# First attention weight loaded in halves on two queues, idle products ahead of it, and a new order of the work in a fused decoder layer

### What is the reference?

```python
def attn(x):                       # "a": causal self-attention, 16 heads of 16
    q, k, v = split_heads(x @ W_qkv.T)
    q, k = rms_norm(rope_a(q)), rms_norm(rope_a(k))
    return softmax(causal(q @ k.T / 4)) @ v @ W_o.T

def xattn(q, kv, seg):             # "b": latent cross attention, 16 heads of 128
    kv_c, q_c = kv @ W_kvc, q @ W_dq                       # 64 and 96 features
    q_nope, q_rope = q_c @ W_uq, rope_b(q_c @ W_qr)
    k_nope, v, k_rope = kv_c @ W_uk, kv_c @ W_uv, rope_b(kv_c @ W_kr)
    s = (q_nope @ k_nope.T + q_rope @ k_rope.T) / sqrt(192)
    s = where((k_id <= seg) & (k_id >= seg - 8), s, -1e30)
    return softmax(s) @ v @ W_xo

def ffn(x):                        # "c", "f", "d": 16 experts, top 4, capacity 128
    w, e = top_k(softmax(x @ gate_w.T), 4); w = w / w.sum()
    y = scatter_add(w * ((silu(xg @ w_gate[e]) * (xg @ w_up[e])) @ w_down[e]))
    return y + (silu(x @ sw_gate) * (x @ sw_up)) @ sw_down     # shared expert

x = layernorm(x + attn(x))
x = layernorm(x + xattn(x, ctx, seg))
y = layernorm(x + ffn(x))
```

### Which lines change?

The query and key columns of the first weight (512 KB) come in two halves, one on SyncE's queue and one on ScalarE's; its value columns (256 KB) come by a transfer and semaphore of their own. TensorE runs 20 bf16 products of 128 columns whose results nobody reads before its first projection, and 12 more behind `a_project_v(0)`. The PSUM banks are dealt out anew, and the waits for banks with them. The fill, the loop and the tail have another order on every engine, in the transfers too. `multiply_wqk` no longer waits for the rotary embedding, and the input of `empty_row` counts on `const_in`, so that readers wait for 8 transfers. Cut, with the rest of the bank table, the fill and the tail left out:

```diff
-        bk_qk = bank[0]
-        bk_v = bank[2]
...
+        bk_qk = bank[6]
+        bk_v = bank[1]
...
-        bk_tr = [bank[4], bank[6]]
-        bk_sa = [bank[4], bank[7], bank[5], bank[6]]
-        bk_ql = [bank[5], bank[5]]
-        bk_qx = [bank[7], bank[6]]
-        bk_sb = [bank[3], bank[6], bank[5], bank[2]]
-        bk_pt = [bank[0], bank[5], bank[4], bank[4]]
-        bk_bv = [bank[3], bank[4]]
...
+        bk_tr = [bank[7], bank[0]]
+        bk_sa = [bank[1], bank[5], bank[0], bank[4]]
+        bk_ql = [bank[0], bank[6]]
+        bk_qx = [bank[2], bank[7]]
+        bk_sb = [bank[5], bank[4], bank[6], bank[1]]
+        bk_pt = [bank[0], bank[5], bank[5], bank[1]]
+        bk_bv = [bank[4], bank[7]]
...
             load_xT(0)
-            load(wqkv, "wqkvT", wqkv_in)
+            qkv = io["wqkvT"].rearrange(chunked, p=P)
+            eng.dma_start(wqkv[:, 0, 0:2 * CM], qkv[:, 0, 0:2 * CM]).then_inc(wqkv_in, 16)
+            eng.dma_start(wqkv[:, :, 2 * CM:3 * CM], qkv[:, :, 2 * CM:3 * CM]).then_inc(wv_in, 16)
...
+            load_ctx(0)
+            load_seg(0)
+            load_x(0)
             load_key_weights()
-            load_ctx(0)
+            load_xT(1)
             load_value_weights()
             load_out_weights()
-            load_xT(1)
-            load_seg(0)
+            load_xT(2)
             load_latent_weights()
-            load_xT(2)
...
             with eng.Fori(5, 16) as i:
                 load_xT(i)
                 load_x(i - 1)
+                swap_latents(i - 2)
+                keep_input(i - 4)
+                load_seg(i - 1)
                 load_ctx(i - 1)
-                swap_latents(i - 2)
-                load_seg(i - 1)
-                keep_input(i - 4)
                 store_rows(i - 4)
...
             load_slots(14)
             load_slots(15)
-            load_gate_up(15)
+            load_sum(0, 4)
+            load_sum(0, 5)
             load_sum(0, 3)
-            load_sum(0, 4)
+            load_sum(0, 6)
             load_sum(0, 1)
-            load_sum(0, 5)
-            load_sum(0, 2)
             load_sum(0, 0)
             load_sum(1, 0)
+            load_sum(1, 1)
+            load_sum(1, 4)
+            load_sum(1, 2)
+            load_sum(0, 2)
+            load_sum(1, 6)
             load_sum(1, 5)
-            load_sum(1, 1)
             load_sum(1, 3)
-            load_sum(1, 2)
-            load_sum(1, 4)
-            store_out(0)
-            load_sum(0, 6)
             load_sum(0, 7)
             load_sum(1, 7)
+            store_out(0)
...
                     eng.wait_ge(const_a_in, 16 * 3)
                 eng.wait_ge(a_qk, t + 1)
                 if not isinstance(t, int):
-                    eng.wait_ge(b_score, 4 * t - 6)
+                    eng.wait_ge(b_attT, 2 * t - 4)
+                    eng.wait_ge(c_slot, t - 3)
                 for s in range(2):
                     for g in range(4):
                         heads = qk_pad[:, H * s + 4 * g:H * s + 4 * g + 4, :].rearrange("p h d -> p (h d)")
@@ -664,7 +666,7 @@
                     eng.wait_ge(a_kT, t + 1)
                     eng.wait_ge(a_v, t + 1)
                     if not isinstance(t, int):
-                        eng.wait_ge(b_score, 4 * t - 5)
+                        eng.wait_ge(b_score, 4 * t - 4)
                 for j in range(4):
                     rows = slice(VW * j, VW * j + VW)
                     mm = eng.matmul(bk_sa[j][:, P * g:P * g + P], kT[rows, g, :], qT[rows, g, :],
@@ -674,8 +676,6 @@
             def a_values(t):
 
                 eng.wait_ge(a_masked, 4 * t + 4)
-                if not isinstance(t, int):
-                    eng.wait_ge(b_pT, 4 * t - 5)
                 for g in range(4):
                     for j in range(4):
                         mm = eng.matmul(bk_av[VW * j:VW * j + VW, P * g:P * g + P], v_a[:, 4 * g + j, :],
@@ -684,16 +684,12 @@
 
             def a_turn_raw(t):
                 eng.wait_ge(a_raw, t + 1)
-                if not isinstance(t, int):
-                    eng.wait_ge(b_rot, 2 * t)
                 for g in range(4):
                     mm = turn(bk_raw[:, P * g:P * g + P], att_raw[:, g, :])
                 mm.then_inc(a_raw_turned, 1)
 
             def a_turn_out(t):
                 eng.wait_ge(a_att, t + 1)
-                if not isinstance(t, int):
-                    eng.wait_ge(b_attT, 2 * t - 3)
                 for c in range(CC):
                     mm = turn(bk_at[:, P * c:P * c + P], att_a[:, P * c:P * c + P])
                 mm.then_inc(a_attT_psum, 1)
@@ -732,9 +728,7 @@
             def b_queries_latent(t, half):
                 eng.wait_ge(b_qc, t + 1)
                 if half == 0 and not isinstance(t, int):
-                    eng.wait_ge(b_pT, 4 * t - 2)
-                if half == 1 and not isinstance(t, int):
-                    eng.wait_ge(b_nope, 2 * t + 1)
+                    eng.wait_ge(b_pT, 4 * t - 3)
                 for j in range(4):
                     pair = slice(P * (4 * half + j), P * (4 * half + j) + P)
                     mm = eng.matmul(bk_ql[half][:, P * j:P * j + P], wqk[:, pair], qcT[:, :], start=True, stop=True)
@@ -752,6 +746,8 @@
                 eng.wait_ge(b_keys, t + 1)
                 eng.wait_ge(kv_turned, 16 * 4 * (t + 1))
                 eng.wait_ge(b_rope, t + 1)
+                if not isinstance(t, int):
+                    eng.wait_ge(b_attT, 2 * t - 1)
                 for i in range(4):
                     for part in range(4):
                         for j in range(4):
@@ -766,9 +762,11 @@
             def b_turn(t, g):
                 eng.wait_ge(b_weights, 4 * t + g + 1)
                 if g == 0 and not isinstance(t, int):
-                    eng.wait_ge(chain_a_rope, 2 * t + 7)
-                if g == 1 and not isinstance(t, int):
                     eng.wait_ge(a_exp, 4 * t + 12)
+                if g == 2 and not isinstance(t, int):
+                    eng.wait_ge(b_pT, 4 * t + 2)
+                if g == 3 and not isinstance(t, int):
+                    eng.wait_ge(a_v, t + 4)
                 for j in range(4):
                     mm = turn(bk_pt[g][:, P * j:P * j + P], prob_b[:, 4 * g + j, :])
                 mm.then_inc(b_pT_psum, 1)
@@ -776,6 +774,8 @@
             def b_values(t, half):
 
                 eng.wait_ge(b_pT, 4 * t + 2 + 2 * half)
+                if half == 1 and not isinstance(t, int):
+                    eng.wait_ge(b_rot, 2 * t + 4)
                 for odd in range(2):
                     heads = prob_bT[:, 8 * half + 4 * odd:8 * half + 4 * odd + 4, :]
                     mm = eng.matmul(bk_bv[half][KVC * odd:KVC * odd + KVC, :].rearrange("p (j q) -> p j q", q=P),
@@ -786,8 +786,6 @@
                 eng.wait_ge(b_attT, 2 * t + half + 1)
                 if isinstance(t, int) and t == 0 and half == 0:
                     eng.wait_ge(wvo_sb, 4)
-                if half == 0 and not isinstance(t, int):
-                    eng.wait_ge(b_v, t + 2)
                 for i in range(4):
                     mm = eng.matmul(bk_bo[:, 0:CM], att_bT[:, 4 * half + i, :], wvo[:, 2 * i + half, :],
                                     start=half == 0 and i == 0, stop=half == 1 and i == 3)
@@ -804,6 +802,8 @@
                 if isinstance(t, int) and t == 0:
                     eng.wait_ge(wlatent_in, 16 * 5)
                 eng.wait_ge(c_xT, t + 1)
+                if not isinstance(t, int):
+                    eng.wait_ge(chain_a_rope, 2 * t + 9)
                 for c in range(CC):
                     mm = eng.matmul(bk_rout[:, 0:E], x2T[:, c, :], wgate[:, c, :], start=c == 0, stop=c == CC - 1)
...
                 at(eng, c_slot, t)
+                if not isinstance(t, int):
+                    eng.wait_ge(b_nope, 2 * t + 5)
                 eng.matmul(bk_rank[:, 0:E], earlier[:, :], chosen_bf[:, :], start=True, stop=False)
...
-            eng.wait_ge(wqkv_in, 16)
+            def keep_warm(n):
+
+                for _ in range(n):
+                    eng.matmul(bk_lat[:, 0:P], ones_bf[:, :], ones_bf[:, :], start=True, stop=True)
+
+            eng.wait_ge(dve_setup, 4)
+            keep_warm(20)
+            eng.wait_ge(wqkv_in, 16 * 2)
             a_project(0)
+            eng.wait_ge(wv_in, 16)
             a_project_v(0)
+            keep_warm(12)
+            multiply_wqk()
             eng.wait_ge(chain_a_rope, 1)
-            multiply_wqk()
-            eng.wait_ge(wqk_sb, 2)
+            a_project(1)
             a_turn(0)
-            multiply_wvo(0)
-            eng.wait_ge(wvo_sb, 1)
             a_scores(0, 0)
             a_scores(0, 1)
             a_scores(0, 2)
             a_scores(0, 3)
-            a_project(1)
-            eng.wait_ge(a_exp, 4)
+            multiply_wvo(0)
             multiply_wvo(1)
             a_project_v(1)
+            a_values(0)
             multiply_wvo(2)
-            a_values(0)
             a_turn_raw(0)
+            multiply_wvo(3)
```

(270 more changed lines are left out.)

621 lines of the change are left out of this document (298 added, 323 removed).

### Where does the old version spend its time?

How to read it: one execution, slowest core, us unless ns; L and a number is a source line. 1 busy time by engine, 2 the same in 40 slices (tenths; PEclk the granted TensorE clock), 3 DMA queues, 4 the chain that set the end, 5 groups by cost and what they waited for, 6 DMA issues and landing times. The chain is left out here.

```text
span 562.9 us, 16507 instructions
## 1 busy us (share of the span) xinstructions
PE 522.0 (93%) x5456; PEld 400.0 (71%) x5456; DVE 386.6 (69%) x1465; ACT 310.3 (55%) x1012; POOL 323.5 (57%) x390
## 2 busy tenths in 40 slices
PE   3889999999999999999999999999999999999950
PEld 1657687778887778878887777888776557666530
DVE  2046868897787979788797979778687542444283
ACT  1333857576584858567484857568466323322233
POOL 2566357776676858567676857666024531444344
PEclk9699999999999999999999999999999999999985
DMA  9805621111111111011101101010411037876573
GB/s 250 243 19 151 176 81 44 60 44 59 42 53 53 34 30 42 17 42 26 38 23 28 42 9 42 20 49 16 134 28 60 11 110 214 188 180 121 136 225 115
DMA packets 61603, 45.83 MB, mean 81 GB/s; under 512 B 16631, under 2 KB 60163, under 8 KB 61569
## 3 DMA queue, kind: packets, MB, share of 16 engines
q1 hardware_dynamic: 54608, 40.20, 24.9%
q0 software_dynamic: 5376, 4.36, 4.3%
q10 hardware_dynamic: 1584, 0.84, 0.6%
HBM read 29.08 MB, written 19.83 MB: 87 GB/s over the span
## 5 line engine op out<-in xcount | busy, mean ns | idle before, releaser
L1338 ACT ACTIVATE prob_b<-score_b,negmax_b 128x128 f32<-128x128 f32 x256 | 99.3, 397 | 80.8 <-DVE negmax_b L1780 80.8
L2202 POOL DMA_INDIRECT slots_dram<-row,slot_no x64 | 64.6, 1010 | 71.3 <-DVE slot_no L1855 47.8
L2142 POOL TENSOR_TENSOR qk_rs<-qk_ms,minus_half 128x16 f32<-128x16 f32 x32 | 95.1, 2973 | 2.7
L1780 DVE CUSTOM_DVE_ANT_0 score_b<-bank,mask_b 128x128 f32<-128x128 f32 x256 | 56.4, 286 | 31.2 <-PE bank L763 27.2
L792 PE MATMUL bank<-wvo,att_bT 128*128 128x256 f32 x256 | 59.7, 385 | 0.0
L792 PEld LDWEIGHTS bank<-wvo,att_bT 128*128 128x128 f32 x256 | 47.3, 190 | 7.9 <-issue 0.5
L2180 POOL TENSOR_SCALAR_AFFINE_SELECT prob_a<-prob_a 128x512 f32<-128x512 f32 x64 | 45.8, 748 | 12.3 <-ACT prob_a L1300 12.1
L2222 POOL DMA_INDIRECT y_dram<-e_out,ex x16 | 24.8, 1553 | 45.1 <-DVE e_out L1887 30.5
L1338 ACT ACTIVATION_READ_ACCUMULATOR prob_b<-score_b,negmax_b 128x1 f32 x256 | 50.0, 196 | 0.0
L1790 DVE TENSOR_TENSOR prob_b<-prob_b,rec_b 128x512 f32<-128x512 f32 x64 | 46.8, 732 | 2.2
L1345 ACT ACTIVATE prob_bT<-bank 128x512 f32<-128x512 f32 x64 | 37.0, 604 | 6.0 <-PE bank L635 4.4
(11 more groups left out here) (172 smaller groups left out, 1208.8 us busy)
## 6 DMA issues: line engine op xcount, KB each, us to landing
ew<-in_ew SPq DMA_DIRECT2D x12, 352.0 KB
slots_dram<-ex SPq DMA_DIRECT2D x16, 136.5 KB
ex<-slots_dram SPq DMA_DIRECT2D x16, 136.5 KB, 2.9
ewd<-in_ewd SPq DMA_DIRECT2D x12, 176.0 KB
xT<-in_xT SPq DMA_DIRECT2D x16, 128.0 KB, 2.1
ctxT<-in_ctxT SPq DMA_DIRECT2D x16, 128.0 KB, 2.1
x_in<-in_x SPq DMA_DIRECT2D x16, 128.0 KB
x2T_all<-x2T SPq DMA_DIRECT2D x16, 128.0 KB, 2.3
```

What stands on the lines that cost most here:

```text
L1338: ins = eng.activation(prob_b[:, h, :], score_b[:, h, :], ACT.Exp, bias=negmax_b[:, h:h + 1], scale=-1.0, accum_out=den_b[:, h:h + 1])
L1780: ins = eng.tensor_tensor_reduce(score_b[:, h, :], bk_sb[g][:, P * j:P * j + P], mask_b[:, :], -SCALE_B, 3.0e38, ALU.add, ALU.min, negmax_ ...
L2142: eng.tensor_tensor(out, eps_tile, minus_half[:, 0:n], ALU.pow).then_inc(done_s, 1)
L2202: eng.indirect_dma_start(out=slots_dram[:, :], out_offset=bass.IndirectOffsetOnAxis(ap=slot_no[:, k:k + 1], axis=0), in_=row[:, :], in_off ...
```

### How long did it take before?

| what | value |
|---|---|
| TensorE busy | 522.0 us, 93% of the span |
| VectorE, ScalarE, GpSimd busy | 69%, 55%, 57% |
| TensorE busy in 0 to 15, 15 to 40, 40 to 70 us | 5.89, 19.87, 27.39 us |
| granted clock 5 to 15, 15 to 20, 20 to 25, 25 to 30 us | 0.96, 0.50, 0.56, 1.00 |
| moved by DMA in 15 to 20 us | 334 GB/s |
| TensorE busy in 70 to 385 us | all of it |
| TensorE busy in 385 to 420, 420 to 450 us | 32.56, 29.73 us |
| TensorE busy in 500 to 540, 540 to 563 us | 37.20, 4.54 us |
| longest waits of TensorE | 7.2 us for the first weight, 4.2 us for ScalarE (L1386) near the end |
| score reductions of `b` on VectorE (L1780) | 256, 56.4 us busy |

### Faster or slower?

The kernel needs nearly the same time, 0.45% less.

The changed kernel takes 564.54 us where the kernel before, run beside it, takes 566.91 us (medians of 20 executions each). The ratio is 0.9955, 95% interval 0.9943 to 0.9968: faster by 0.45%; the two medians are 2.4 us apart. The profiled execution took 563.32 us with a span of 561.6 us, against 564.61 and 562.9 us before.

The account below looks back on a forecast made before the run. The prediction took TensorE to set the time, with the loop unchanged; 3.0 us at the start, 0.5 in the drain and 1.5 at the end sum to 5.0 us less, giving 563.0 us, range 558.5 to 567.3.

Parts of the forecast that it names:

- the change neither adds nor removes products in the loop, so eleven iterations cost what they cost: Loop, TensorE: one iteration of 25.07 us between output products of the cross attention was to stay unchanged.
- The start (3.0 us predicted): Before the loop: 2.0 us off the weight wait, 1.5 us for clock and fill, less 0.5 us.
- the weight in halves: Start: TensorE waits 7.20 us for the whole 768 KB weight; first products need two thirds, on two queues, saving 2.0 us.
- idle products and the fill together: Start: idle products bring the faster pace earlier and tile 1's first projection fills a wait, together 1.5 us.
- later key weights and a window mask on GpSimd: Start: key weights land about 0.8 us later behind 256 KB, GpSimd masks before its first root; 0.5 us subtracted.
- the whole first term: Start: the 2.0 us taken off TensorE's wait for the first weight.
- The tail (0.5 us gain predicted): Drain between loop and experts, where TensorE idles 2.7 us: 0.5 us gained.
- The end (1.5 us gain predicted): Last loads and groups: 0.6 us from the last expert's earlier projection, about 0.9 us from group 1's sum loaded second.
- 0.6 predicted: End: the scatter starts some 3 us earlier, but the last loads also wait for the last f_upper, so 0.6 us.
- the 0.9 us said: End: group 1's sum is loaded second, not third, for about 0.9 us.
- The rival named in the prediction: Loop: a_scores' wait or bank order loses 0.7 us in each of eleven iterations, 7.7 us, giving 570.7; slower: chance 0.11.

### Why the prediction held in direction and range and missed in its terms

**What was predicted.** 563.0 us against 567.98, 5.0 us less: 3.0 at the start, 0.5 in the tail, 1.5 at the end, and nothing in the loop. Measured were 564.54 us, in the range, and 2.4 us less than the 566.91 us of the kernel before beside it. The direction was right and the gain half of what was said, but it is not made of the terms named. That the direction came out is luck: in the profiled executions everything outside the loop together cost 1.2 us, and with the loop's gain alone taken away the kernel took 0.9997 of the time before.

**The main cause is the loop.** The step "the change neither adds nor removes products in the loop, so eleven iterations cost what they cost" failed. An iteration went from 25.06 to 24.81 us, 0.25 us less, 2.75 us over eleven: as much as the whole gain. The new order puts the two `b_values` pieces (64 columns of the array) side by side and straight ahead of `b_scores` (32 rows); before, each stood between products of another form. That is two changes of form fewer in an iteration. With `a_out` put back between the two pieces, and no product or operand changed, an iteration took 25.06 us again and the kernel 567.11 us, 0.9997 of the kernel before. So one change of form costs about 0.12 us here. `a_project` put in the middle of the 32-row `a_scores` cost 0.31 us for two changes. The Trainium skill, TensorEngine Tiling (Array Packing), Key Properties, says that changing the tiling mode, not just the tile, drains TensorE. The traces agree in that each change costs time, 0.12 to 0.16 us; the emptying itself is in no row.

**Why the profile of before did not warn.** TensorE was shown as busy for all of 70 to 385 us but 0.2. The ends of matmuls are modelled, so the loss lies inside rows that touch. It can be read from the distance of starts: in the loop the two `b_values` took 1.01 us each to the next piece, where eight of its products in a row take 1.87 us, and `a_scores` in two halves took 0.65 + 0.65 us in the fill where 1.10 us is its time undivided. All of these stood in the trace of before, the 1.87 us in its tail, where nothing stands between the two pieces:

```profile
396.66 1.94 PE L781 MATMUL bank<-prob_bT,v_b 128*64 128x512 f32 x8
398.53 0.44 PE L635 MATMUL bank<-ident,att_a 128*128 128x128 f32 x2
```

**The start (3.0 us predicted).** Three terms: 2.0 us for the weight in halves, 1.5 us for idle products and the fill together, less 0.5 us for later key weights and a window mask on GpSimd. The weight in halves did what was said, 1.5 us instead of 2.0: the first projection starts at 5.66 us, not 7.20. But the chain does not run through it. The next stage needs the key weights, and these landed at 14.0 to 15.9 us in the kernels with the changed start, where the kernel before started that product at 13.72 us. With the key weights loaded ahead of the 256 KB of context and x again, and GpSimd's mask put behind its first roots, the product started at 13.89 us and the loop's first `b_out` stood at 103.17 us instead of 104.3 to 106.8; how the two edits share this was not measured. The delay of these weights, 0.8 us in the prediction and in the changed kernel's profile (some 13.2 to 14.0 us), was counted only as a subtraction; the step that failed is that the wait behind it takes the whole first term. Without the idle products the kernel took 564.22 us, 0.9941 of before, no worse: the first projection was slower (3.78 us for 2.94), and TensorE then waited 4.71 us for the key weights. What the fill did gain, 1.6 us in one profiled execution, is less than the 2.6 us by which kernels with an equal start scatter at the loop's beginning; its sure size stays open.

**The tail (0.5 us gain predicted).** It lost 2.2 us in the profiled executions: TensorE's waits between the loop's last `b_out` and the shared expert's last output products did not shrink but grew from 2.7 to 3.9 us, and some of its work ran at a lower clock. The new order takes `b_out(13)` from between `b_scores(14)` and `b_turn(14, 0)`, so TensorE waits 1.42 us there, and the granted clock behind it falls (0.89 over 405 to 420 us, 0.77 to 0.89 in four other kernels with this tail, 1.00 in the kernel before). Sixteen latent products took 2.50 us instead of 1.95, eight rope products 1.91 instead of 1.06. With 24 idle products in that wait the clock stayed at 1.00, this part was 1.5 us shorter, and the kernel took 561.94 us, 0.9909 of before against 0.9955: the fall of the clock behind this one gap costs 1.5 us by the traces and 2.6 us by the times, about as much again as the change won.

**The end (1.5 us gain predicted).** That the last loads are held by the shared expert's last upper product (`f_upper`) and not by the scatter was right: they are issued 1.95 us behind that piece's start, where it was 2.52, 0.57 us sooner for 0.6 predicted. Group 1 did come sooner, by the 0.9 us said: 2.05 us behind group 0 instead of 3.00. The step that failed is that this reaches the end. Group 2's other sum was now loaded behind four others, and VectorE waited for it, 2.00 us in the changed kernel's profile and 0.49 to 0.95 in five others; and on GpSimd four of the later groups stood 2.2 to 2.3 us apart instead of 1.66, so that from group 2 to group 7 it took 10.6 us instead of 9.5. In six kernels with this end it took 29.8 to 31.2 us from the last `f_upper` to the end, before 30.4: at most 0.6 us gained. With that one load moved ahead it took 28.8 us in one execution, which the measured time (0.9952) does not show.

**The rival named in the prediction**, that the loop might lose 0.7 us an iteration because `a_scores` now waits for all score reductions, did not come: no row of the loop waits.

### What carries over to other kernels?

Where TensorE is shown as busy without a gap, compare the starts of pieces, not their busy time, and count how often the form of product (rows and columns of the array in use) changes in a loop: pieces of one form side by side saved 0.12 us a change here, with no product taken away. A transfer brought forward is worth only what the next transfer in the chain lets through, so follow the chain to the second wait before the first is counted as a gain. When work is moved away from a wait in a tail, look at the granted clock behind the gap: here it cost 1.5 us on top of the gap itself, and idle products in the gap won that back.

### What did the runs show of the hardware?

- A change of the form of product cost TensorE 0.12 to 0.16 us (25.06 against 24.81 us, and 3.23 against 2.92 us, for two changes each), and no row shows it as idle.
- Wait gaps of 0.58 and 1.42 us in the tail, with little else but short pieces between, were followed by a granted clock of 0.77 to 0.89 over 405 to 420 us; 24 bf16 products of 128 columns (1.50 us) in the longer gap kept it at 1.00. In the kernel before, gaps of 0.17, 0.86 and 0.32 us there, with 3.7 us of full products ahead of them, left it at 1.00.
- When GpSimd starts a small operation while VectorE adds two tiles of SBUF, the small one ends with the add. The changed kernel's timeline, near the end:

```profile
546.76 0.68 DVE L1916 TENSOR_TENSOR prob_b<-prob_b,x2T_all 128x512 f32<-128x512 f32 x1
...
546.98 0.55 POOL L2236 TENSOR_SCALAR fin_neg<-fin_mv 128x2 f32<-128x2 f32 x1
...
549.01 0.68 DVE L1916 TENSOR_TENSOR prob_b<-prob_b,x2T_all 128x512 f32<-128x512 f32 x1
...
549.23 0.55 POOL L2236 TENSOR_SCALAR fin_neg<-fin_mv 128x2 f32<-128x2 f32 x1
...
551.47 0.23 POOL L2236 TENSOR_SCALAR fin_neg<-fin_mv 128x2 f32<-128x2 f32 x1
```

  The first two `fin_neg` start inside an add and take 0.55 us, the third takes 0.23. The Trainium skill, SBUF — State Buffer, SBUF: two separate sides, says that VectorE with two SBUF inputs and GpSimd lock a shared pair of ports for a whole instruction. The trace agrees: both long ones end some 0.1 us behind the add. Such meetings are why these groups stood 2.25 us apart and not 1.66: in each, `fin_neg` took 0.55 us instead of 0.23 and `fin_bias` 0.47 instead of 0.20.
- Kernels with the same start had the key weights at 14.01 to 15.93 us and the loop's beginning at 104.3 to 106.8 us: the fill scatters by 2 us and more from one execution to the next, while the loop's iteration repeats to 0.01 us.
